# Attention kernel on one core: pair tiles laid out channel, column, token in place of channel, token, column

## The chip, the cores and the metric

The kernel runs on one core of one Trainium2 chip. The metric is the device time of one execution in microseconds. The engines are TensorE (PE in the rows, its weight loads PEld), VectorE (DVE), ScalarE (ACT), GpSimd (POOL) and SyncE (SP, which here only issues the transfers).

## What is computed

The input x has the shape (16, 128, 256, 64): batch, channel, height, width. It is normalized in 32 groups of 4 channels; then three 1x1 convolutions with ReLU give q, k and v; for each sample and each of the 64 columns there is softmax attention over the 256 positions of the column; a fourth 1x1 convolution with ReLU follows, and x is added. Cut to what matters:

```python
q = relu(conv1x1(gn(x), wq) + bq).transpose(0, 3, 2, 1)      # k and v alike
attn = einsum('bwhc,bwgc->bwhg', q, k) / sqrt(C)
out = einsum('bwhg,bwgc->bwhc', softmax(attn), v).transpose(0, 3, 2, 1)
x = x + relu(conv1x1(out, wfc) + bfc)
```

## The kernel before

One whole sample lies in SBUF, 128 channels on the partitions and 256 x 64 float32 values behind each other, token (height) by token: the 64 columns of a token are neighbours. Two such buffers `x_sample` alternate; SP stores a finished sample and loads the next but one into the same buffer.

The work goes by pairs of columns (PAIR = 2): 32 pairs in a sample, N = 512 steps in all, in one software pipeline. A pair is 512 values on each partition. On each engine the order of instructions is written out by hand in a function `step(i, ...)`, and semaphores tie the engines. In step i the kernel works on v and the scores of pair i, on q and k of pair i+1, on the transposed probabilities and the attention output of pair i-1, on the last convolution of pair i-2, and on the normalized input `xn` of pair i+3.

To keep float32 accuracy with float16 products, a float32 value is split: `x_hi` is its float16 rounding and `x_lo` the float16 rest, and a product is three matmuls (hi·hi, lo·hi, hi·lo). So it is with q, k and with `o`, the attention output.

What each engine does in a step, in its order:

- PE: 12 matmuls into `vf_ps` (v, 128 columns each), 12 into `s_ps` (scores, 256 each; they wait for `k_lo` and `q_lo` of POOL), 3 into `q_ps` and 3 into `k_ps` (512 each), 8 transposes into `t_ps`, 3 into `vf_ps` (the last convolution), 8 float32 matmuls into `o_ps`. Those made by the helper `product` all stand under L203.
- DVE: L426 reciprocal, L429 two scalings of probabilities, L437 `v`, L443 reciprocal, L448 two row maxima, L452 `o_lo`, L459 `xn` (reads two columns of `x_sample`, writes a dense tile), L464 `k_hi`, L467 `probsT`, then L373 none, one or two statistics instructions for the next sample, then L487 the residual: it adds the result in `q_ps` to two columns of `x_sample` in place.
- ACT: L284 exponentials, L296 `x_hi`, L300 `o_hi`, L305 `q`, L308 `k`, L311 `probsT`, L315 `q_hi`, L319 the last convolution's ReLU.
- POOL: L340 scaling of probabilities (after L443 of DVE), L346 `x_lo`, L350 `k_lo` (after `k_hi` of DVE), L352 `q_lo`.

The statistics of the next sample are 32 L373 instructions spread over 20 of a sample's 32 steps (p = 4 to 23), in the pattern 2, 2, 1, 2, 1 and so on; small instructions that put them together follow in steps 25 to 28 (`aggregate`, `group_means`, `group_variance`, `hand_over`). This is so in 15 of the 16 samples; the last has no next one.

Before the change all tiles of a pair are laid out [channel, token, column], as the columns lie in `x_sample`: the two columns' values of one token are neighbours. Attention works on one column at a time, so its matmuls read these tiles with a step of two elements, while L459 and L487 read and write `x_sample` in runs of two neighbouring float32 values with 64 values from one run to the next. The attention output `o_ps` comes column by column; L300 and L452 put it into `o_hi` and `o_lo` with a step of two.

Of the kernel before, what the change touches and what calls it, by code (L numbers as in the profile page):

```python
# [23 lines left out]
F16 = mybir.dt.float16  # L24
ALU = mybir.AluOpType
# [10 lines left out]
def build(nc, x, wq, bq, wk, bk, wv, bv, wfc, bfc, out):  # L36
# [17 lines left out]
    with ExitStack() as ctx:  # L54
# [9 lines left out]
        X = [sb(f"x_sample{n}", [C, HW]) for n in range(2)]  # L64
        Xhw = [t[:, :].rearrange("c (h w) -> c h w", w=W) for t in X]

        xn = [sb(f"xn{n}", [C, H, PAIR]) for n in range(2)]
        x_hi = [sb(f"x_hi{n}", [C, H, PAIR], F16) for n in range(2)]
        x_lo = [sb(f"x_lo{n}", [C, H, PAIR], F16) for n in range(2)]
        q32, k32 = sb("q32", [C, H, PAIR]), sb("k32", [C, H, PAIR])  # L70
        q_hi, q_lo = sb("q_hi", [C, H, PAIR], F16), sb("q_lo", [C, H, PAIR], F16)
        k_hi, k_lo = sb("k_hi", [C, H, PAIR], F16), sb("k_lo", [C, H, PAIR], F16)
        v_sb = [sb(f"v{n}", [128, PAIR, HALVES, C]) for n in range(2)]
        probs = [[sb(f"probs{n}_w{w}", [128, HALVES, H]) for w in range(PAIR)] for n in range(2)]
        probsT = [sb(f"probsT_w{w}", [128, HALVES, H]) for w in range(PAIR)]
        negmax = [sb(f"negmax_w{w}", [128, HALVES]) for w in range(PAIR)]
        sums = [sb(f"sums_w{w}", [128, HALVES]) for w in range(PAIR)]
        rsum = [sb(f"rsum_w{w}", [128, HALVES]) for w in range(PAIR)]
        o_hi, o_lo = sb("o_hi", [C, H, PAIR], F16), sb("o_lo", [C, H, PAIR], F16)

        ident = sb("ident", [128, 128])
        w_raw = sb("w_raw", [128, 4, C])
# [15 lines left out]
        norm, norm_next = sb("norm", [C, 2]), sb("norm_next", [C, 2])  # L98

        q_ps, k_ps, vf_ps, o_ps = bank("q_ps"), bank("k_ps"), bank("vf_ps"), bank("o_ps")  # L100
        q_hw, k_hw = (t[:, :].rearrange("c (h w) -> c h w", w=PAIR) for t in (q_ps, k_ps))
        f_hw = vf_ps[:, :].rearrange("c (h w) -> c h w", w=PAIR)
        o_wh = o_ps[:, :].rearrange("c (w h) -> c w h", w=PAIR)
        s_ps = [bank(f"s_ps{w}") for w in range(PAIR)]
        t_ps = [bank(f"t_ps{w}") for w in range(PAIR)]
# [93 lines left out]
        @block.tensor  # L199
        def _(pe):  # L200
            def product(psum, pairs):
                for n, (stationary, moving) in enumerate(pairs):
                    last = nc.tensor.matmul(psum, stationary, moving, start=(n == 0), stop=(n == len(pairs) - 1))  # L203
                return last

            def step(i, par):

                nxt = 1 - par
                if live(i):

# [12 lines left out]
                    for w in range(PAIR):
                        wait(pe, exp_done[w], i)
                        for a in range(HALVES):
                            rows = slice(a * 128, (a + 1) * 128)
                            last = product(s_ps[w][:, a * H:(a + 1) * H],
                                           [(q_hi[:, rows, w], k_hi[:, :, w]), (q_hi[:, rows, w], k_lo[:, :, w]),
                                            (q_lo[:, rows, w], k_hi[:, :, w])])
                        last.then_inc(s_in_psum[w], 1)  # L230
                if live(i + 1):


                    wait(pe, x_lo_done, i + 2)
                    wait(pe, res_done, i - 2)
                    for m, psum, ready in ((0, q_hw, q_in_psum), (1, k_hw, k_in_psum)):
                        product(psum, [(wT_hi[:, m, :], x_hi[nxt][:, :, :]), (wT_lo[:, m, :], x_hi[nxt][:, :, :]),
                                       (wT_hi[:, m, :], x_lo[nxt][:, :, :])]).then_inc(ready, 1)
                if live(i - 1):


                    for w in range(PAIR):
                        wait(pe, probs_done[w], i)
                        for a in range(HALVES):
                            for b in range(HALVES):
                                last = nc.tensor.transpose(t_ps[w][:, b * H + a * 128:b * H + (a + 1) * 128],  # L246
                                                           probs[nxt][w][:, a, b * 128:(b + 1) * 128], ident[:, :])
                        last.then_inc(t_in_psum[w], 1)
                if live(i - 2):

                    wait(pe, o_lo_done, i - 1)
                    wait(pe, v_done, min(i + 1, N) if isinstance(i, int) else i + 1)
                    product(f_hw, [(wT_hi[:, 3, :], o_hi[:, :, :]), (wT_lo[:, 3, :], o_hi[:, :, :]),
                                   (wT_hi[:, 3, :], o_lo[:, :, :])]).then_inc(f_in_psum, 1)
                if live(i - 1):

                    if not live(i - 2) or not live(i):
                        wait(pe, v_done, i)
                    for w in range(PAIR):
# [12 lines left out]
            pe.wait_ge(ones_done, 1)
            nc.tensor.matmul(k_ps[:, 0:C], minus_one[:, :], bv_row[:, :], start=True, stop=True).then_inc(wT_in_psum, 1)
            pe.wait_ge(wT_split, 4)
            steps(pe, step, -1, N + 1)

        @block.scalar
        def _(act):
# [9 lines left out]
            def step(i, par):  # L288
# [8 lines left out]
                if live(i - 2):  # L297

                    wait(act, v_in_psum if live(i) else o_in_psum, i + 1 if live(i) else i - 1)
                    nc.scalar.activation(o_hi[:, :, :].rearrange("c h w -> c w h"), o_wh, ACT.Identity,  # L300
                                         bias=b_raw[:, 2:3]).then_inc(o_hi_done, 1)
                if live(i + 1):

                    wait(act, q_in_psum, i + 2)
                    nc.scalar.activation(q32[:, :, :], q_hw, ACT.Relu, bias=bq_scaled[:, :],  # L305
                                         scale=SCALE).then_inc(q32_done, 1)
                    wait(act, k_in_psum, i + 2)
                    nc.scalar.activation(k32[:, :, :], k_hw, ACT.Relu, bias=b_raw[:, 1:2]).then_inc(k32_done, 1)  # L308
# [7 lines left out]
                if live(i - 2):  # L316
                    wait(act, f_in_psum, i - 1)

                    nc.scalar.activation(q_hw, f_hw, ACT.Relu, bias=b_raw[:, 3:4]).then_inc(y_done, 1)  # L319
                if live(i):  # L320
                    softmax_exp(i, par, 0)

# [47 lines left out]
        def _(dve):  # L370
# [48 lines left out]
            def step(i, par, buf, p, measured=None, statistic=None):  # L419
# [29 lines left out]
                                                AX.X, ALU.max, negate=True).then_inc(max_done[w], 1)  # L449
                if live(i - 2):  # L450
                    wait(dve, o_hi_done, i - 1)
                    nc.vector.scalar_tensor_tensor(o_lo[:, :, :].rearrange("c h w -> c w h"), o_wh, b_raw[:, 2:3],  # L452
                                                   o_hi[:, :, :].rearrange("c h w -> c w h"),
                                                   ALU.add, ALU.subtract).then_inc(o_lo_done, 1)
                if live(i + LEAD):
                    ahead = static and p + LEAD >= PAIRS
                    col = (p + LEAD - PAIRS if ahead else p + LEAD) * PAIR
                    wait(dve, x_lo_done, i + 2)
                    nc.vector.tensor_scalar(xn[nxt][:, :, :],  # L459
                                            Xhw[1 - buf if ahead else buf][:, :, bass.ds(col, PAIR)],  # L460
                                            norm[:, 0:1], norm[:, 1:2], ALU.subtract, ALU.mult).then_inc(xn_done, 1)
                if live(i + 1):
                    wait(dve, k32_done, i + 2)
# [101 lines left out]
```

## Time and profile before

| | us |
|---|---|
| median of 3 runs | 3481.54 |
| lowest, highest run | 3479.78, 3482.66 |
| the profiled execution's own time | 3481.28 |
| its span in the profile | 3479.5 |
| busy: PE / DVE / ACT / POOL | 3400.3 / 3259.7 / 3076.8 / 2286.0 |

The profiled execution lies 0.26 us below the median of the runs. Its own time is 1.8 us more than its span. Busy time is the sum of the stretches in which an engine had an instruction; matmuls are pipelined, so that a busy PE need not be at its peak.

### The profile page before, as it was taken

The numbers are of one execution on the slowest core, as the hardware profiler recorded it, in microseconds if no ns is written. First come the engines' busy times: TensorE is split into PE (matmuls) and PEld (weight loads), VectorE is DVE, ScalarE is ACT, GpSimd is POOL, SyncE is SP. The second block draws the span as 40 slices with busy tenths as digits, with TensorE's granted clock in tenths as the row PEclk, the third lists the DMA queues.
The fourth block names the chain that finished last, engine by engine and source line by source line (L and its number), as shares of the span: only waits on it lengthen the run. The fifth ranks groups of instructions, "written<-read, shape, count | busy, mean of one in ns | idle before, by whom it ended". The sixth has DMA issues, their size and how long they took to land.

```text
span 3479.5 us, 75733 instructions
## 1 busy us (share of the span) xinstructions
PE 3400.3 (98%) x25094; PEld 2584.7 (74%) x25094; DVE 3259.7 (94%) x6904; ACT 3076.8 (88%) x7682; POOL 2286.0 (66%) x2070
## 2 busy tenths in 40 slices
PE   5999999999999999999999999999999999999996
PEld 3777777777777777777777777777777777777775
DVE  7999999999999999989999999999999999999885
ACT  4999999899998999989999899998999989999996
POOL 3666666666666666666666666666666666666664
PEclk9999999999999999999999999999999999999998
DMA  4004040040400404013040210403004040040202
GB/s 196 0 0 193 0 178 15 0 193 0 193 0 31 162 0 193 0 70 123 0 193 0 113 81 0 193 0 155 39 0 193 0 193 0 23 170 0 97 0 97
DMA packets 38090, 269.33 MB, mean 77 GB/s; under 512 B 4737, under 2 KB 5250, under 8 KB 5250
## 3 DMA queue, kind: packets, MB, share of 16 engines
q1 hardware_dynamic: 38018, 268.72, 19.5%
q14 instruction: 69, 0.57, 0.0%
q8 instruction: 3, 0.05, 0.0%
HBM read 134.48 MB, written 134.22 MB: 77 GB/s over the span
## 4 chain that ended last, share of the span: by engine, by line
PE 89%; DVE 7%; issue 1%; ACT 1%; POOL 0%; SPq 0%; DMA 0%; DVEq 0%; POOLq 0%; ACTq 0%
PE o_ps L203 24%; PE s_ps L203 19%; PE vf_ps L203 18%; PE t_ps L246 11%; PE q_ps L203 9%; PE k_ps L203 8%; DVE negmax_w L448 1%; DVE o_lo L452 1%; DVE x_sample L487 1%; DVE probsT_w L467 1%; DVE probs_w L429 1%; DVE pieces L373 1%; DVE v L437 0%; ACT q L305 0%; ACT k L308 0%
## 5 line engine op out<-in xcount | busy, mean ns | idle before, releaser
L340 POOL TENSOR_TENSOR probs_w<-probs_w,rsum_w 128x512 f32<-128x512 f32 x512 | 533.1, 1041 | 715.0 <-DVE rsum_w L443 715.0
L203 PE MATMUL o_ps<-probsT_w,v 128*128 128x256 f32 x4096 | 977.6, 381 | 0.5 <-ACT probsT_w L311 0.5
L284 ACT ACTIVATE probs_w<-s_ps,negmax_w 128x256 f32<-128x256 f32 x2048 | 947.6, 493 | 0.0
L203 PEld LDWEIGHTS o_ps<-probsT_w,v 128*128 128x128 f32 x4096 | 735.5, 189 | 206.2 <-ACT probsT_w L311 117.1
L350 POOL TENSOR_TENSOR k_lo<-k,k_hi 128x512 f16<-128x512 f32 x512 | 593.4, 1159 | 414.4 <-DVE k_hi L464 414.4
L448 DVE TENSOR_REDUCE negmax_w<-s_ps 128x2 f32<-128x512 f32 x1024 | 673.3, 679 | 4.0 <-PE s_ps L203 4.0
L305 ACT ACTIVATE q<-q_ps,bq_scaled 128x512 f32<-128x512 f32 x512 | 352.4, 688 | 322.1 <-PE q_ps L203 322.1
L346 POOL TENSOR_TENSOR x_lo<-xn,x_hi 128x512 f16<-128x512 f32 x512 | 596.7, 1166 | 1.6 <-ACT x_hi L296 1.6
L352 POOL TENSOR_TENSOR q_lo<-q,q_hi 128x512 f16<-128x512 f32 x512 | 597.4, 1167 | 0.0
L203 PE MATMUL s_ps<-k_hi,q_hi 128*128 128x256 f16 x2048 | 563.2, 275 | 6.0 <-POOL q_lo L352 5.9
L246 PEld LDWEIGHTS t_ps<-ident,probs_w 128*128 128x128 f32 x4096 | 478.8, 141 | 113.6 <-POOL probs_w L340 13.6
L203 PE MATMUL s_ps<-k_hi,q_lo 128*128 128x256 f16 x2048 | 562.5, 275 | 0.0
L203 PE MATMUL s_ps<-k_lo,q_hi 128*128 128x256 f16 x2048 | 562.3, 275 | 0.0
L246 PE MATMUL t_ps<-ident,probs_w 128*128 128x128 f32 x4096 | 536.0, 273 | 9.0 <-POOL probs_w L340 7.0
L284 ACT ACTIVATION_READ_ACCUMULATOR probs_w<-s_ps,negmax_w 128x1 f32 x2048 | 463.1, 226 | 0.0
L487 DVE TENSOR_TENSOR x_sample<-x_sample,q_ps 128x512 f32<-128x512 f32 (+1 forms) x512 | 368.9, 721 | 83.8 <-ACT q_ps L319 82.0
L300 ACT ACTIVATE o_hi<-o_ps,b_raw 128x512 f16<-128x512 f32 x512 | 434.1, 848 | 1.1 <-PE o_ps L203 1.1
L452 DVE SCALAR_TENSOR_TENSOR o_lo<-o_ps,b_raw,o_hi 128x512 f16<-128x512 f32 x512 | 408.4, 798 | 1.7 <-ACT o_hi L300 1.7
L203 PE MATMUL vf_ps<-wT_hi,x_hi 128*128 128x128 f16 x2048 | 369.5, 219 | 0.0
L203 PE MATMUL vf_ps<-wT_lo,x_hi 128*128 128x128 f16 x2048 | 369.4, 219 | 0.0
L203 PE MATMUL vf_ps<-wT_hi,x_lo 128*128 128x128 f16 x2048 | 369.4, 219 | 0.0
L459 DVE TENSOR_SCALAR xn<-x_sample,norm 128x512 f32<-128x512 f32 (+1 forms) x512 | 361.4, 706 | 1.6 <-POOL x_lo L346 1.5
(67 smaller groups left out, 6856.2 us busy)
## 6 DMA issues: line engine op xcount, KB each, us to landing
x_sample<-in_x SPq DMA_DIRECT2D x128, 1024.0 KB, 7.3
out_x<-x_sample SPq DMA_DIRECT2D x128, 1024.0 KB, 9.4
w_raw<-in_L_conv_wq SPq DMA_DIRECT2D x1, 64.0 KB
w_raw<-in_L_conv_wk SPq DMA_DIRECT2D x1, 64.0 KB
w_raw<-in_L_conv_wv SPq DMA_DIRECT2D x1, 64.0 KB
w_raw<-in_L_conv_wfc SPq DMA_DIRECT2D x1, 64.0 KB
b_raw<-in_L_conv_bq SPq DMA_DIRECT2D x1, 0.5 KB
b_raw<-in_L_conv_bk SPq DMA_DIRECT2D x1, 0.5 KB
```

The source lines that it names most:

```text
L203: last = nc.tensor.matmul(psum, stationary, moving, start=(n == 0), stop=(n == len(pairs) - 1))
L246: last = nc.tensor.transpose(t_ps[w][:, b * H + a * 128:b * H + (a + 1) * 128], probs[nxt][w][:, a, b * 128:(b + 1) * 128], ident[:, :])
L284: last = nc.scalar.activation(probs[par][w][:, a, :], s_ps[w][:, a * H:(a + 1) * H], ACT.Exp, bias=negmax[w][:, a:a + 1], accum_out=sums[w ...
L300: nc.scalar.activation(o_hi[:, :, :].rearrange("c h w -> c w h"), o_wh, ACT.Identity, bias=b_raw[:, 2:3]).then_inc(o_hi_done, 1)
L340: nc.gpsimd.tensor_tensor(probs[nxt][1][:, :, :], probs[nxt][1][:, :, :], rsum[1][:, :].rearrange("p (a o) -> p a o", o=1).to_broadcast([1 ...
L346: nc.gpsimd.tensor_tensor(x_lo[par][:, :, :], xn[par][:, :, :], x_hi[par][:, :, :], ALU.subtract).then_inc(x_lo_done, 1)
L350: nc.gpsimd.tensor_tensor(k_lo[:, :, :], k32[:, :, :], k_hi[:, :, :], ALU.subtract).then_inc(k_lo_done, 1)
L352: nc.gpsimd.tensor_tensor(q_lo[:, :, :], q32[:, :, :], q_hi[:, :, :], ALU.subtract).then_inc(q_lo_done, 1)
L448: nc.vector.tensor_reduce(negmax[w][:, :], s_ps[w][:, :].rearrange("p (a g) -> p a g", g=H), AX.X, ALU.max, negate=True).then_inc(max_done ...
L452: nc.vector.scalar_tensor_tensor(o_lo[:, :, :].rearrange("c h w -> c w h"), o_wh, b_raw[:, 2:3], o_hi[:, :, :].rearrange("c h w -> c w h") ...
L459: nc.vector.tensor_scalar(xn[nxt][:, :, :], Xhw[1 - buf if ahead else buf][:, :, bass.ds(col, PAIR)], norm[:, 0:1], norm[:, 1:2], ALU.subt ...
L487: nc.vector.tensor_tensor(place, place, q_hw, ALU.add).then_inc(res_done, 1)
```

## The change

All tiles of a pair (`xn`, `x_hi`, `x_lo`, `q32`, `k32`, `q_hi`, `q_lo`, `k_hi`, `k_lo`, `o_hi`, `o_lo`, and the views of `q_ps`, `k_ps` and `vf_ps`) become [channel, column, token]. Inside a tile a column's 256 tokens are then neighbours. `x_sample` keeps its layout, so that L459 and L487 now walk it with the column outermost: 256 single float32 values, each 64 values from the last, and this twice.

```diff
-        xn = [sb(f"xn{n}", [C, H, PAIR]) for n in range(2)]
+        xn = [sb(f"xn{n}", [C, PAIR, H]) for n in range(2)]
...
-        o_hi, o_lo = sb("o_hi", [C, H, PAIR], F16), sb("o_lo", [C, H, PAIR], F16)
+        o_hi, o_lo = sb("o_hi", [C, PAIR, H], F16), sb("o_lo", [C, PAIR, H], F16)
...
-                                       [(x_hi[par][:, tok, w], wT_hi[:, 2, :]), (x_hi[par][:, tok, w], wT_lo[:, 2, :]),
-                                        (x_lo[par][:, tok, w], wT_hi[:, 2, :])])
+                                       [(x_hi[par][:, w, tok], wT_hi[:, 2, :]), (x_hi[par][:, w, tok], wT_lo[:, 2, :]),
+                                        (x_lo[par][:, w, tok], wT_hi[:, 2, :])])
...
-                                           [(q_hi[:, rows, w], k_hi[:, :, w]), (q_hi[:, rows, w], k_lo[:, :, w]),
-                                            (q_lo[:, rows, w], k_hi[:, :, w])])
+                                           [(q_hi[:, w, rows], k_hi[:, w, :]), (q_hi[:, w, rows], k_lo[:, w, :]),
+                                            (q_lo[:, w, rows], k_hi[:, w, :])])
...
-                    nc.scalar.activation(o_hi[:, :, :].rearrange("c h w -> c w h"), o_wh, ACT.Identity,
+                    nc.scalar.activation(o_hi[:, :, :], o_wh, ACT.Identity,
...
-                    nc.vector.scalar_tensor_tensor(o_lo[:, :, :].rearrange("c h w -> c w h"), o_wh, b_raw[:, 2:3],
-                                                   o_hi[:, :, :].rearrange("c h w -> c w h"),
+                    nc.vector.scalar_tensor_tensor(o_lo[:, :, :], o_wh, b_raw[:, 2:3],
+                                                   o_hi[:, :, :],
...
-                                            Xhw[1 - buf if ahead else buf][:, :, bass.ds(col, PAIR)],
+                                            Xhw[1 - buf if ahead else buf][:, :, bass.ds(col, PAIR)].rearrange("c h w -> c w h"),
...
-                    place = Xhw[1 - buf if behind else buf][:, :, bass.ds(col, PAIR)]
+                    place = Xhw[1 - buf if behind else buf][:, :, bass.ds(col, PAIR)].rearrange("c h w -> c w h")
                     wait(dve, y_done, i - 1)
-                    nc.vector.tensor_tensor(place, place, q_hw, ALU.add).then_inc(res_done, 1)
+                    nc.vector.tensor_tensor(place, place, q_wh, ALU.add).then_inc(res_done, 1)
```

No instruction is added, removed or moved on any engine. What stands on VectorE before, from a residual through the `o_lo` and `xn` of the next step (the last figures are the form of the output):

```order
L487 TENSOR_TENSOR x_sample<-x_sample,q_ps 128x256x2
L426 RECIPROCAL rsum_w<-sums_w 128x2
L429 TENSOR_SCALAR probs_w<-probs_w,rsum_w 128x256 x2
L437 TENSOR_TENSOR v<-vf_ps,neg_bv 128x512
L443 RECIPROCAL rsum_w<-sums_w 128x2
L448 TENSOR_REDUCE negmax_w<-s_ps 128x2 x2
L452 SCALAR_TENSOR_TENSOR o_lo<-o_ps,b_raw,o_hi 128x2x256
L459 TENSOR_SCALAR xn<-x_sample,norm 128x512
```

And with the change, at the same place:

```order
L487 TENSOR_TENSOR x_sample<-x_sample,q_ps 128x2x256
L426 RECIPROCAL rsum_w<-sums_w 128x2
L429 TENSOR_SCALAR probs_w<-probs_w,rsum_w 128x256 x2
L437 TENSOR_TENSOR v<-vf_ps,neg_bv 128x512
L443 RECIPROCAL rsum_w<-sums_w 128x2
L448 TENSOR_REDUCE negmax_w<-s_ps 128x2 x2
L452 SCALAR_TENSOR_TENSOR o_lo<-o_ps,b_raw,o_hi 128x512
L459 TENSOR_SCALAR xn<-x_sample,norm 128x512
```

The same instructions stand in the same order; L487 goes from 256 runs of two to two series of 256 singles, L452 from two interleaved series to one dense run. The output of L459 is dense in both; its input changes as that of L487 does.

## Rows read from the trace of the kernel before

**Rows 1.** The page: busy time by engine, and the chain that ended last.

```profile
PE 3400.3 (98%) x25094; PEld 2584.7 (74%) x25094; DVE 3259.7 (94%) x6904; ACT 3076.8 (88%) x7682; POOL 2286.0 (66%) x2070
...
PE 89%; DVE 7%; issue 1%; ACT 1%; POOL 0%; SPq 0%; DMA 0%; DVEq 0%; POOLq 0%; ACTq 0%
```

**Rows 2.** Windows: seven steps without statistics, then steps with them (us, busy, instructions).

```profile
1733.00:1779.00 46.00, 46.00 (x344) 35.24 (x343) 40.25 (x85) 41.86 (x106) 31.03 (x29) 1.00 0.38 142
1779.00:1879.00 100.00, 100.00 (x742) 76.54 (x741) 98.65 (x207) 90.88 (x229) 67.67 (x62) 1.00 0.25 103
```

**Rows 3.** Chain that ended last, 1733 to 1900: start us, us, what.

```profile
1754.85 1.36 PE s_ps L203 x12
1756.21 0.65 PE q_ps L203 x3
...
1761.43 1.36 PE s_ps L203 x12
...
1794.37 1.44 PE s_ps L203 x12
...
1827.38 1.45 PE s_ps L203 x12
```

**Rows 4.** Timeline of DVE through one step with two statistics instructions, and after.

```profile
1784.04 0.75 DVE L459 TENSOR_SCALAR xn<-x_sample,norm 128x512 f32<-128x512 f32 x1
1784.72 0.41 DVE L464 CAST k_hi<-k 128x512 f16<-128x512 f32 x1
...
1785.65 1.27 DVE L373 BATCH_NORM_STATS2 pieces<-x_sample 128x6 f32<-128x512 f32 x2
1786.84 0.72 DVE L487 TENSOR_TENSOR x_sample<-x_sample,q_ps 128x512 f32<-128x512 f32 x1
1787.48 0.15 DVE L426 RECIPROCAL rsum_w<-sums_w 128x2 f32<-128x2 f32 x1
...
1788.80 0.15 DVE L443 RECIPROCAL rsum_w<-sums_w 128x2 f32<-128x2 f32 x1
...
1790.05 0.80 DVE L452 SCALAR_TENSOR_TENSOR o_lo<-o_ps,b_raw,o_hi 128x512 f16<-128x512 f32 x1
1790.74 0.75 DVE L459 TENSOR_SCALAR xn<-x_sample,norm 128x512 f32<-128x512 f32 x1
1791.41 0.41 DVE L464 CAST k_hi<-k 128x512 f16<-128x512 f32 x1
...
1792.35 0.67 DVE L373 BATCH_NORM_STATS2 pieces<-x_sample 128x6 f32<-128x512 f32 x1
```

**Rows 5.** Timeline of POOL beside it.

```profile
1789.03 1.04 POOL L340 TENSOR_TENSOR probs_w<-probs_w,rsum_w 128x512 f32<-128x512 f32 x1 [1.53 <-DVE rsum_w L443]
1790.03 1.17 POOL L346 TENSOR_TENSOR x_lo<-xn,x_hi 128x512 f16<-128x512 f32 x1
```

**Rows 6.** Timelines of POOL and DVE early in the program.

```profile
36.38 2.27 POOL L346 TENSOR_TENSOR x_lo<-xn,x_hi 128x512 f16<-128x512 f32 x2 [1.61 <-ACT x_hi L296]
...
37.57 1.36 DVE L459 TENSOR_SCALAR xn<-x_sample,norm 128x512 f32<-128x512 f32 x1 [1.52 <-POOL x_lo L346]
...
47.43 0.57 DVE L459 TENSOR_SCALAR xn<-x_sample,norm 128x512 f32<-128x512 f32 x1
```

**Rows 7.** Groups of DVE instructions, shapes apart: count, busy us, mean ns.

```profile
L452 DVE SCALAR_TENSOR_TENSOR o_lo<-o_ps,b_raw,o_hi 128x512 f16<-128x512 f32 x512 | 408.4, 798 | 1.7 <-ACT o_hi L300 1.7
...
L437 DVE TENSOR_TENSOR v<-vf_ps,neg_bv 128x512 f32<-128x512 f32 x512 | 348.8, 681 | 0.1
...
L518 DVE COPY neg_bv<-k_ps 128x128 f32<-128x128 f32 x1 | 0.3, 278 | 0.0
```

**Rows 8.** Timeline of DVE: residuals with a wait, before and after the statistics' end.

```profile
1699.56 0.73 DVE L487 TENSOR_TENSOR x_sample<-x_sample,q_ps 128x512 f32<-128x512 f32 x1 [0.53 <-ACT q_ps L319]
...
1733.47 0.73 DVE L487 TENSOR_TENSOR x_sample<-x_sample,q_ps 128x512 f32<-128x512 f32 x1 [0.53 <-ACT q_ps L319]
```

More of the change, by code:

```diff
@@ L65, in build @@
         Xhw = [t[:, :].rearrange("c (h w) -> c h w", w=W) for t in X]
-        xn = [sb(f"xn{n}", [C, H, PAIR]) for n in range(2)]
[L68 to L72, printed above, removed]
+        xn = [sb(f"xn{n}", [C, PAIR, H]) for n in range(2)]
+        x_hi = [sb(f"x_hi{n}", [C, PAIR, H], F16) for n in range(2)]
+        x_lo = [sb(f"x_lo{n}", [C, PAIR, H], F16) for n in range(2)]
+        q32, k32 = sb("q32", [C, PAIR, H]), sb("k32", [C, PAIR, H])
+        q_hi, q_lo = sb("q_hi", [C, PAIR, H], F16), sb("q_lo", [C, PAIR, H], F16)
+        k_hi, k_lo = sb("k_hi", [C, PAIR, H], F16), sb("k_lo", [C, PAIR, H], F16)
         v_sb = [sb(f"v{n}", [128, PAIR, HALVES, C]) for n in range(2)]
@@ L100, in build @@
         q_ps, k_ps, vf_ps, o_ps = bank("q_ps"), bank("k_ps"), bank("vf_ps"), bank("o_ps")
-        q_hw, k_hw = (t[:, :].rearrange("c (h w) -> c h w", w=PAIR) for t in (q_ps, k_ps))
-        f_hw = vf_ps[:, :].rearrange("c (h w) -> c h w", w=PAIR)
+        q_wh, k_wh = (t[:, :].rearrange("c (w h) -> c w h", w=PAIR) for t in (q_ps, k_ps))
+        f_wh = vf_ps[:, :].rearrange("c (w h) -> c w h", w=PAIR)
         o_wh = o_ps[:, :].rearrange("c (w h) -> c w h", w=PAIR)
@@ L235, in step @@
                     wait(pe, res_done, i - 2)
-                    for m, psum, ready in ((0, q_hw, q_in_psum), (1, k_hw, k_in_psum)):
+                    for m, psum, ready in ((0, q_wh, q_in_psum), (1, k_wh, k_in_psum)):
                         product(psum, [(wT_hi[:, m, :], x_hi[nxt][:, :, :]), (wT_lo[:, m, :], x_hi[nxt][:, :, :]),
@@ L252, in step @@
                     wait(pe, v_done, min(i + 1, N) if isinstance(i, int) else i + 1)
-                    product(f_hw, [(wT_hi[:, 3, :], o_hi[:, :, :]), (wT_lo[:, 3, :], o_hi[:, :, :]),
+                    product(f_wh, [(wT_hi[:, 3, :], o_hi[:, :, :]), (wT_lo[:, 3, :], o_hi[:, :, :]),
                                    (wT_hi[:, 3, :], o_lo[:, :, :])]).then_inc(f_in_psum, 1)
@@ L304, in step @@
                     wait(act, q_in_psum, i + 2)
-                    nc.scalar.activation(q32[:, :, :], q_hw, ACT.Relu, bias=bq_scaled[:, :],
+                    nc.scalar.activation(q32[:, :, :], q_wh, ACT.Relu, bias=bq_scaled[:, :],
                                          scale=SCALE).then_inc(q32_done, 1)
                     wait(act, k_in_psum, i + 2)
-                    nc.scalar.activation(k32[:, :, :], k_hw, ACT.Relu, bias=b_raw[:, 1:2]).then_inc(k32_done, 1)
+                    nc.scalar.activation(k32[:, :, :], k_wh, ACT.Relu, bias=b_raw[:, 1:2]).then_inc(k32_done, 1)
                 if live(i - 1):
@@ L317, in step @@
                     wait(act, f_in_psum, i - 1)
-                    nc.scalar.activation(q_hw, f_hw, ACT.Relu, bias=b_raw[:, 3:4]).then_inc(y_done, 1)
+                    nc.scalar.activation(q_wh, f_wh, ACT.Relu, bias=b_raw[:, 3:4]).then_inc(y_done, 1)
                 if live(i):
```

## The prediction

> **What bounds the kernel now.** I read the page first. PE is busy 98% and carries 89% of the chain that ended last, DVE is busy 94% and carries 7% [rows 1]. That alone makes PE the bound, but 94% is an average over two kinds of steps, so I read those apart. In the seven steps without statistics DVE is busy 40.25 us of 46.00, and so has 5.75 / 7 = 0.82 us to spare in each. In the steps with statistics it is busy 98.65 us of 100 [rows 2]: almost nothing. PE is busy all the time in both.
>
> The chain of waits gives the length of a step. Without statistics one scores block follows the other after 1761.43 - 1754.85 = 6.58 us. With statistics five steps take 1827.38 - 1794.37 = 33.01 us, 6.60 each [rows 3]. That is still PE's pace. DVE's own pace there is read from two `xn` starts around a step with two L373: 1790.74 - 1784.04 = 6.70 us [rows 4], with no idle time between. A step with one L373 is 1.27 - 0.67 = 0.60 shorter [rows 4], so 6.10. In the pattern 2, 2, 1, 2, 1 the mean is (3 x 6.70 + 2 x 6.10) / 5 = 6.46. DVE is late by 0.1 us in one step and makes it good in the next. So in 20 of 32 steps the reader should see two engines with hardly 0.14 us between them, PE at 6.60 and DVE at 6.46. What the change takes off PE is worth little there, and what it puts on DVE beyond 0.14 us is paid in full.
>
> **What the change does.** No instruction moves, so all of it is in durations. There are four kinds.
>
> Matmuls that lose a step of two (scores and v). Twelve score matmuls of 256 columns take 1.36 us, 113 ns each; three of 512 columns on dense operands take 0.65, or 108 ns for 256 columns [rows 3]. The stride costs between nothing and 12 x 5 = 0.06 us a step. I take 0.05, as these are the only rows that compare strided and dense columns. It counts only where PE sets the pace.
>
> `o_hi` and `o_lo` become dense. `o_lo` takes 798 ns, while `v`, the same engine with a PSUM and an SBUF input and all dense, takes 681 [rows 7]. So `o_lo` gains up to 0.12 us. I price it at nothing, since what follows it is held by something else, as the next kind shows. `o_hi` on ACT is a write with the same stride, and ACT has slack: 90.88 us of 100 [rows 2].
>
> `xn` (L459). Its row says 0.75 us, but much of that is a wait. It started at 1790.74 while POOL's `x_lo` ran from 1790.03 to 1791.20, and ended at 1791.49, 0.29 after POOL [rows 4, 5]. Early in the program one `xn` that met two `x_lo` (36.38 to 38.65) took 1.36 and ended at 38.93, 0.28 after them; another, with POOL idle, took 0.57 [rows 6]. So `xn` shares a resource with POOL that POOL holds to its end, and the path is L443 on DVE, L340 and L346 on POOL, then `xn`, `k_hi`: 1791.41 - 1788.80 = 2.61 us. A quicker `o_lo` only lets `xn` wait longer. A slower `xn` puts all its extra behind POOL's end, on the path.
>
> The residual (L487): 0.72 us [rows 4] against 681 ns for the dense `v` [rows 7]. Here 256 runs of two, read and written, cost just 0.04 us more than dense data.
>
> With the change both L459 and L487 make 512 single hops in place of 256 runs of two. No row shows a single hop, so I bound it. Lower bound: the surcharge goes by the number of runs and doubles. Then L487 pays another 0.04, and `xn` as much again as it pays over the dense `k_hi`, 0.57 - 0.41 = 0.16 [rows 4, 6]; together 0.20. Upper bound: a run of one costs as much as a run of two does now, so the streaming part doubles. The fixed part of an instruction follows from two dense ones, 681 ns for 512 values and 278 for 128 [rows 7]: (681 - 278) / 384 = 1.05 ns a value, and 0.14 or so fixed; with 0.15 L487 pays another 0.57 and `xn` 0.42; together 0.99. I take three quarters of the upper end, as the 0.16 on `xn` shows that a change of run is not free: L487 +0.44, `xn` +0.31, together 0.75 us a step. This is the largest choice in the forecast.
>
> The Trainium skill has a figure for it. "Vector Engine (DVE) Microarchitecture Reference", § 5.2 Measured stream behaviour on trn2, says that a port keeps its rate only in runs of at least two adjacent 4-byte words, and gives 1.73 ns a column for one source hopping every element against 1.05 for dense, 1.98 with all three streams hopping, and 2.5 for small steps. By it the two together would cost an estimated 0.5 to 1.1 us a step, and the sum would be about 3620 to 3850 us. The present rows agree with its first half: runs of two go at nearly full rate.
>
> **The sum.**
>
> - Steps with statistics, 15 samples x 20 = 300: DVE's pace becomes 6.46 + 0.75 = 7.21 against 6.60 now, +0.61 each: +183 us.
> - The end of the statistics, 15 times: from the residual at 1699.56 to that at 1733.47 are five steps and 33.91 us [rows 8], longer than five PE steps (32.9). DVE waits only at the end, 0.53. So they become 33.91 - 0.53 + 5 x 0.75 = 37.13, +3.2 each: +48 us.
> - The other 137 steps: DVE's 0.82 us to spare [rows 2] just covers 0.75. PE's gain of 0.05 could show (-7 us), but the later `k_hi` makes `k_lo` and `q_lo` on POOL later, for which the scores wait, and that eats it. I take 0. Were the cover gone, each 0.1 us would be 14 us.
>
> Total +231. The profiled execution took 3481.28 us, 0.26 under the median of the runs, so the forecast is 3712 us, 6.6% slower. Each 0.1 us of surcharge is worth 300 x 0.1 + 15 x 0.5 = 37.5 us. The upper bound 0.99 gives 3802, the lower bound 0.20: 300 x 0.06 + 15 x 0.47 = +25, less up to 7, about 3500.
>
> **The rivals.**
>
> 1. Hops are free, and PE's gain is all that is left. For it: the residual pays only 0.04 us for its runs now, and PE is 98% busy. Against it: `xn` uncontended is 0.16 slower than the dense `k_hi`. DVE's 6.46 stays under PE's 6.55, and 512 x 0.05 = 26 us are won: 3455 us, faster. The point from which it decides is a surcharge of about 0.1 us a step. Chance 0.12, a sliver of it within 0.2%.
> 2. The surcharge goes by the count of runs: about 3500 us, slower by 0.5%. The same evidence. Chance 0.06.
> 3. `xn` loses its fast mode. That it waits for POOL, and takes 0.57 where the dense `v` takes 0.68, says that it uses two ports. As a slow one it wouldn't wait for POOL: from L443 to `xn` are 1.94 us, or 1.82 with the quicker `o_lo`; then 0.60 and the 0.40 for hops, so `k_hi` comes 2.8 after L443, against 2.61 + 0.31 = 2.9 in the forecast. That gives 3712 - 0.1 x 375 = about 3675. Chance 0.08. The skill's "VectorE: DVE Perf Modes", § What auto-detection actually checks, lets the fast mode be taken where the outermost counts of source and destination are even, which 2 and 256 are; by it this rival would not happen.
> 4. Hops of read and write add up in L487, or the two ports of `xn`, which now ask for neighbouring words, get in each other's way: L487's upper surcharge taken twice gives 0.99 + 0.57 = 1.56 us, so 3712 + 8.1 x 37.5 = about 4016. No row speaks for it but none excludes it. Chance 0.10.
>
> The forecast itself (surcharge 0.4 to 1.1 us, 3580 to 3845) has 0.64. The range that holds 8 in 10 takes in rival 3 and the near part of rival 4: 3560 to 3870. Faster by over 0.2%, which is about what a measurement of this kernel can tell from no change: 0.11. Within 0.2%: 0.03. Slower: 0.86.
>
> **What would show it.** L487 near 1.16 us and `xn` ending about 0.6 us behind POOL's `x_lo`. DVE busy near 100% in the statistics stretch with PE idle there, waiting for `q_lo` or for `o_lo`, and scores blocks 7.2 us apart; steps without statistics still near 6.6. `o_lo` near 681 ns and score matmuls nearer 109 ns apart. L487 under 0.8 us would make the forecast wrong towards rivals 1 and 2, over 1.4 towards rival 4. If `xn` overlaps POOL's `x_lo` and ends before it, rival 3 holds.

## The result, and the profile after

The changed kernel takes 3756.24 us (median of 4 runs, 3754.61 to 3757.38), the kernel before beside it 3481.51 us. The ratio is 1.0789 (95% interval 1.0771 to 1.0808): 275 us or 7.9% slower. The forecast was 3712 us, with a range of 3560 to 3870.

The page of the changed kernel, busy time by engine and the chain that ended last, against [rows 1]:

```profile
PE 3599.9 (96%) x25094; PEld 2568.9 (68%) x25094; DVE 3638.1 (97%) x6904; ACT 3060.8 (82%) x7682; POOL 2282.3 (61%) x2070
...
DVE 73%; PE 19%; issue 5%; ACT 2%; POOL 0%; SPq 0%; DMA 0%; DVEq 0%; POOLq 0%; ACTq 0%
```

VectorE has taken the chain over: 73% of it, where it was 7%. Its busy time rose by 378 us. PE's busy time rose too, by 200 us, though its matmuls did not get longer: part of their waiting is counted as busy, so the chain is the better witness.

The groups of the changed kernel, shapes apart (count, busy us, mean ns, idle before):

```profile
L487 DVE TENSOR_TENSOR x_sample<-x_sample,q_ps 128x512 f32<-128x512 f32 x486 | 634.4, 1305 | 27.4 <-ACT q_ps L319 23.2
...
L459 DVE TENSOR_SCALAR xn<-x_sample,norm 128x512 f32<-128x512 f32 x486 | 505.9, 1041 | 1.3 <-POOL x_lo L346 1.2
...
L452 DVE SCALAR_TENSOR_TENSOR o_lo<-o_ps,b_raw,o_hi 128x512 f16<-128x512 f32 x512 | 379.4, 741 | 0.8 <-ACT o_hi L300 0.8
L437 DVE TENSOR_TENSOR v<-vf_ps,neg_bv 128x512 f32<-128x512 f32 x512 | 349.4, 682 | 0.2
```

L487 went from 720 to 1305 ns: +0.585 us a step. `o_lo` gained only 0.06 [rows 7].

Timelines of DVE and POOL in the changed kernel, against [rows 4, 5]: a step with two statistics instructions, and `xn` behind GpSimd's `x_lo`.

```profile
1921.65 1.05 DVE L459 TENSOR_SCALAR xn<-x_sample,norm 128x512 f32<-128x512 f32 x1
...
1924.74 1.30 DVE L487 TENSOR_TENSOR x_sample<-x_sample,q_ps 128x512 f32<-128x512 f32 x1
...
1929.20 1.04 DVE L459 TENSOR_SCALAR xn<-x_sample,norm 128x512 f32<-128x512 f32 x1
```

```profile
1920.96 1.16 POOL L346 TENSOR_TENSOR x_lo<-xn,x_hi 128x512 f16<-128x512 f32 x1
```

From `xn` to `xn` are 7.55 us, where it was 6.70. `x_lo` ends at 1922.12 and `xn` at 1922.70, 0.58 behind it where it was 0.29. Early in the program, with GpSimd idle, `xn` takes 0.85 us, where it was 0.57 [rows 6]; this is the timeline of DVE there:

```profile
46.88 0.85 DVE L459 TENSOR_SCALAR xn<-x_sample,norm 128x512 f32<-128x512 f32 x1
```

So the surcharge of `xn` is 0.28 us alone and 0.29 behind `x_lo`, though its row grew by 0.33 on the mean. With L487's 0.585 the two come to 0.865 us a step; the forecast had 0.75.

The scores, PE's timeline of the changed kernel, from the first of the twelve to the first matmul of q:

```profile
1925.49 0.27 PE L203 MATMUL s_ps<-k_hi,q_hi 128*128 128x256 f16 x1
...
1926.80 0.38 PE L203 MATMUL q_ps<-x_hi,wT_hi 128*128 128x512 f16 x1
```

1.31 us for twelve, 109.2 ns each, where it was 113. The gain on PE is there, and it is spent in waiting. Of the waits of the changed kernel (us in total, times, longest), those of PE and of its weight loads on VectorE:

```profile
PEld o_ps L203 <- DVE probsT_w L467: 207.9, 429, 0.6
...
PEld vf_ps L203 <- DVE o_lo L452: 72.9, 233, 2.0
...
PE o_ps L203 <- DVE probsT_w L467: 50.2, 246, 0.2
```

`probsT` stands behind `xn` and `k_hi` on VectorE; it held the weight loads of `o_ps` up 429 times, 0.48 us each, and the matmuls themselves 246 times, 0.2 us each; most of this is in the steps with statistics. The first kind of wait is in part hidden under matmuls that are still running.

### The profile page after: what moved, and what is told of

Same layout as the page of the kernel before. It is cut to its first block, busy times and chain, and to the rows that moved or that the text cites. A ratio compares the mean times of both kernels' runs of the same rounds, so it can differ in the third digit from the quotient of the medians.

```text
span 3753.3 us, 75733 instructions
## 1 busy us (share of the span) xinstructions
PE 3599.9 (96%) x25094; PEld 2568.9 (68%) x25094; DVE 3638.1 (97%) x6904; ACT 3060.8 (82%) x7682; POOL 2282.3 (61%) x2070
## 4 chain that ended last, share of the span: by engine, by line
DVE 73%; PE 19%; issue 5%; ACT 2%; POOL 0%; SPq 0%; DMA 0%; DVEq 0%; POOLq 0%; ACTq 0%
DVE x_sample L487 13%; DVE negmax_w L448 11%; DVE xn L459 9%; DVE pieces L373 8%; DVE o_lo L452 7%; DVE probs_w L429 6%; DVE probsT_w L467 6%; PE o_ps L203 5%; DVE v L437 5%; PE s_ps L203 4%; PE vf_ps L203 4%; DVE k_hi L464 4%; PE t_ps L246 2%; PE q_ps L203 2%; PE k_ps L203 2%
## 5 line engine op out<-in xcount | busy, mean ns | idle before, releaser
L203 PE MATMUL o_ps<-probsT_w,v 128*128 128x256 f32 x4096 | 1071.9, 391 | 50.7 <-DVE probsT_w L467 50.2
L340 POOL TENSOR_TENSOR probs_w<-probs_w,rsum_w 128x512 f32<-128x512 f32 x512 | 532.3, 1040 | 896.2 <-DVE rsum_w L443 896.2
L203 PEld LDWEIGHTS o_ps<-probsT_w,v 128*128 128x128 f32 x4096 | 719.0, 189 | 367.2 <-DVE probsT_w L467 207.9
L305 ACT ACTIVATE q<-q_ps,bq_scaled 128x512 f32<-128x512 f32 x512 | 351.8, 687 | 457.9 <-PE q_ps L203 457.9
L487 DVE TENSOR_TENSOR x_sample<-x_sample,q_ps 128x512 f32<-128x512 f32 (+1 forms) x512 | 668.8, 1306 | 35.3 <-ACT q_ps L319 31.1
L448 DVE TENSOR_REDUCE negmax_w<-s_ps 128x2 f32<-128x512 f32 x1024 | 650.3, 675 | 4.1 <-PE s_ps L203 4.1
L246 PE MATMUL t_ps<-ident,probs_w 128*128 128x128 f32 x4096 | 562.0, 276 | 14.5 <-POOL probs_w L340 13.4
L459 DVE TENSOR_SCALAR xn<-x_sample,norm 128x512 f32<-128x512 f32 (+1 forms) x512 | 533.1, 1041 | 1.3 <-POOL x_lo L346 1.2
L284 ACT ACTIVATION_READ_ACCUMULATOR probs_w<-s_ps,negmax_w 128x1 f32 x2048 | 450.6, 220 | 0.0
L296 ACT ACTIVATE x_hi<-xn 128x512 f16<-128x512 f32 x512 | 324.6, 634 | 137.8 <-PE vf_ps L203 96.9
L319 ACT ACTIVATE q_ps<-vf_ps,b_raw 128x512 f32<-128x512 f32 x512 | 338.7, 662 | 64.3 <-PE vf_ps L203 62.9
L452 DVE SCALAR_TENSOR_TENSOR o_lo<-o_ps,b_raw,o_hi 128x512 f16<-128x512 f32 x512 | 379.4, 741 | 0.8 <-ACT o_hi L300 0.8
```

Source lines behind the costliest of these rows:

```text
L284: last = nc.scalar.activation(probs[par][w][:, a, :], s_ps[w][:, a * H:(a + 1) * H], ACT.Exp, bias=negmax[w][:, a:a + 1], accum_out=sums[w ...
L305: nc.scalar.activation(q32[:, :, :], q_wh, ACT.Relu, bias=bq_scaled[:, :], scale=SCALE).then_inc(q32_done, 1)
L340: nc.gpsimd.tensor_tensor(probs[nxt][1][:, :, :], probs[nxt][1][:, :, :], rsum[1][:, :].rearrange("p (a o) -> p a o", o=1).to_broadcast([1 ...
L448: nc.vector.tensor_reduce(negmax[w][:, :], s_ps[w][:, :].rearrange("p (a g) -> p a g", g=H), AX.X, ALU.max, negate=True).then_inc(max_done ...
L452: nc.vector.scalar_tensor_tensor(o_lo[:, :, :], o_wh, b_raw[:, 2:3], o_hi[:, :, :], ALU.add, ALU.subtract).then_inc(o_lo_done, 1)
L459: nc.vector.tensor_scalar(xn[nxt][:, :, :], Xhw[1 - buf if ahead else buf][:, :, bass.ds(col, PAIR)].rearrange("c h w -> c w h"), norm[:, ...
```

## The experiments

All are timed or profiled beside the kernel before on the same chip (3481.5 to 3483.5 us).

### The residual's order undone

```diff
-                    place = Xhw[1 - buf if behind else buf][:, :, bass.ds(col, PAIR)].rearrange("c h w -> c w h")
+                    place = Xhw[1 - buf if behind else buf][:, :, bass.ds(col, PAIR)]
                     wait(dve, y_done, i - 1)
-                    nc.vector.tensor_tensor(place, place, q_wh, ALU.add).then_inc(res_done, 1)
+                    nc.vector.tensor_tensor(place, place, q_wh.rearrange("c w h -> c h w"), ALU.add).then_inc(res_done, 1)
```

> The changed kernel with L487 alone back in the old order: x_sample in runs of two, and now q_ps is read with a step of 256 values. Theory 1 (the time was lost to single hops on x_sample in VectorE's path, about 375 us per us of surcharge in a step): if hops cost on SBUF only, L487 goes from 1306 to about 750 ns and the time from 3756 by 0.55 x 375 = 206 to about 3550 us. Theory 2 (a single hop costs whatever memory is read, PSUM too): L487 stays above 1000 ns and the time at 3650 or more. Theory 3 (the loss is in xn and its hold on the resource shared with GpSimd, since PE waits for what follows k_hi; the residual lies in slack): less than 60 us come back, 3700 or more, whatever L487 takes.

Measured: 3560.16 us, ratio 1.0222 (1.0204 to 1.0239), L487 at 715 ns. Of the 275 us 196 came back. The group of L487 in this kernel:

```profile
L487 DVE TENSOR_TENSOR x_sample<-x_sample,q_ps 128x512 f32<-128x512 f32 x486 | 347.7, 715 | 45.9 <-ACT q_ps L319 44.4
```

It now jumps 1 KB from value to value in `q_ps`, and that costs nothing. So theory 2 falls, and so does theory 3: the residual isn't in slack. By the 0.59 us that L487 gave back it should have been 0.59 x 375 = 221 us; 25 are missing. The groups show L429 at 390 ns, where the changed kernel has 358:

```profile
L429 DVE TENSOR_SCALAR probs_w<-probs_w,rsum_w 128x256 f32<-128x256 f32 x1024 | 357.5, 390 | 18.1
```

It is a scaling on VectorE. This kernel's timelines of POOL and DVE, behind a step with one statistics instruction, show where it lengthens:

```profile
1835.04 1.17 POOL L352 TENSOR_TENSOR q_lo<-q,q_hi 128x512 f16<-128x512 f32 x1
...
1834.97 0.70 DVE L487 TENSOR_TENSOR x_sample<-x_sample,q_ps 128x512 f32<-128x512 f32 x1
1835.78 0.84 DVE L429 TENSOR_SCALAR probs_w<-probs_w,rsum_w 128x256 f32<-128x256 f32 x2
```

With the short residual back in front of it, L429 meets GpSimd's `q_lo`, which the slower `xn` has made late, and ends 0.41 us behind it: the two instructions take 0.84 us, where they take 0.62 in the changed kernel. This is so in the 8 steps of a sample that follow one statistics instruction; 120 x 0.22 = 26 us is about what is missing. This is read from the trace; no run tested it by itself.

### The order of `xn` undone, and both

```diff
-                    nc.vector.tensor_scalar(xn[nxt][:, :, :],
-                                            Xhw[1 - buf if ahead else buf][:, :, bass.ds(col, PAIR)].rearrange("c h w -> c w h"),
+                    nc.vector.tensor_scalar(xn[nxt][:, :, :].rearrange("c w h -> c h w"),
+                                            Xhw[1 - buf if ahead else buf][:, :, bass.ds(col, PAIR)],
```

> The changed kernel with L459 alone back in the old order: x_sample is read in runs of two, and the dense tile xn is written with a step of 256 values. Theory 1 with reads that cost and writes that don't: xn ends 0.29 us behind the end of x_lo on GpSimd in place of 0.57, and the time falls by 0.28 x 375 = 105 to about 3650 us. Theory 2 (a write hop costs like a read hop): xn ends 0.5 us or more behind, and the time stays within 30 us of 3756. Theory 3 (xn is the main loss): the time falls by 200 or more, to 3550 or less.

Measured: 3698.83 us (ratio 1.0622, 1.0604 to 1.0640), 57 us less than the changed kernel, so between theories 1 and 2. Written in hops, `xn` is hardly quicker than read in hops:

```profile
47.47 0.79 DVE L459 TENSOR_SCALAR xn<-x_sample,norm 128x512 f32<-128x512 f32 x1
```

0.79 us alone, against 0.85 and 0.57. Behind `x_lo` it looks like this, from the timelines of POOL and DVE of this kernel:

```profile
1905.06 1.16 POOL L346 TENSOR_TENSOR x_lo<-xn,x_hi 128x512 f16<-128x512 f32 x1
...
1905.74 1.03 DVE L459 TENSOR_SCALAR xn<-x_sample,norm 128x512 f32<-128x512 f32 x1
1906.56 0.46 DVE L464 CAST k_hi<-k 128x512 f16<-128x512 f32 x1
```

`xn` ended at 1906.77, 0.55 behind the end of `x_lo` at 1906.22, but `k_hi` started only 0.34 behind it. Before the change `k_hi` started 0.21 behind [rows 4, 5], and in the changed kernel 0.49, by its timelines:

```profile
1900.94 1.16 POOL L346 TENSOR_TENSOR x_lo<-xn,x_hi 128x512 f16<-128x512 f32 x1
...
1902.59 0.41 DVE L464 CAST k_hi<-k 128x512 f16<-128x512 f32 x1
```

On the path 0.15 us were saved. At the forecast's price, 375 us for each us, that is 56 of the 57.

> The changed kernel with both L459 and L487 back in the old order; the hops are now on xn (writes) and on q_ps (reads), and all matmuls read dense operands. Theory 1 with hops that cost on reads of SBUF only: PE sets the pace again and keeps its gain of 12 x 4.1 ns = 0.05 us a step, 3455 us, 0.8% under the kernel before. Theory 2 (hops cost everywhere): 3600 or more. If it comes out near 3481 the gain on PE is not worth anything on the path.

Measured: 3506.57 us, ratio 1.0067 (1.0050 to 1.0084): not the 3455 of hops that cost on reads alone. The writes of `xn` keep 0.14 us on the path (`k_hi` starts 0.35 behind the end of `x_lo`, where it was 0.21), and L429 takes 381 ns on the mean, against 360 before the change. With statistics a step takes 6.69 us, against 6.61 in the kernel before. In the last sample, which has none, it is another matter: from its statistics' end, L397's last row, to the end of the span this kernel takes 281.7 us, the kernel before 283.4.

### The residual's order changed alone, in the kernel before

```diff
-                    place = Xhw[1 - buf if behind else buf][:, :, bass.ds(col, PAIR)]
+                    place = Xhw[1 - buf if behind else buf][:, :, bass.ds(col, PAIR)].rearrange("c h w -> c w h")
                     wait(dve, y_done, i - 1)
-                    nc.vector.tensor_tensor(place, place, q_hw, ALU.add).then_inc(res_done, 1)
+                    nc.vector.tensor_tensor(place, place, q_hw.rearrange("c h w -> c w h"), ALU.add).then_inc(res_done, 1)
```

> The kernel before with the order of L487 alone changed to column outermost, as in the change; q_ps is read with a step of two. All tiles and all else stay. Theory 1: L487 takes about 1300 ns (0.585 more). Steps with statistics go to 6.46 + 0.585 = 7.05 us against 6.60, 300 x 0.45 = 135 us, and the statistics' ends cost 15 x (5 x 0.585 - 0.53) = 36 us: about 3652 us. Theory 3 (the residual lies in slack, xn is what counts): within 30 us of 3481.

Measured: 3652.19 us, ratio 1.0485 (1.0467 to 1.0502), L487 at 1322 ns. Theory 1 gave 3652; theory 3 is out. One line of the change, without any of its tiles, makes 169 of the 275 us.

### What a hop costs: read, write, and the step

Four variants of the changed kernel, one run each. In each, L487's source or destination in `x_sample` is replaced by a dense tile. The first:

```diff
+        dense = sb("dense", [C, PAIR, H])
...
-                    nc.vector.tensor_tensor(place, place, q_wh, ALU.add).then_inc(res_done, 1)
+                    nc.vector.tensor_tensor(dense[:, :, :], place, q_wh, ALU.add).then_inc(res_done, 1)
```

> The changed kernel, in which L487 reads x_sample in single hops but writes its sum to a dense tile of its own; x_sample isn't updated, so this leaves out the residual in the output. It is for the duration of L487: if the read hop pays all of it, 1306 ns as in the change; if reads and writes each pay a part that adds up, about 1000; if writes pay it, 720. The time follows by 375 us per us.

The second reads the tile, filled with zeros, and writes `place`: `tensor_tensor(place, dense[:, :, :], q_wh, ALU.add)`.

> The changed kernel, in which L487 reads a dense tile of zeros in place of x_sample and writes its sum to x_sample in single hops; the output lacks the input x. If writes pay in full and reads in parallel with them, 1306 ns; if they add, 1000; if reads alone pay, 720 ns.

The groups of both (the added line makes L487 to L488):

```profile
L488 DVE TENSOR_TENSOR dense<-x_sample,q_ps 128x512 f32<-128x512 f32 x512 | 533.4, 1042 | 50.8 <-ACT q_ps L320 48.5
```

```profile
L488 DVE TENSOR_TENSOR x_sample<-dense,q_ps 128x512 f32<-128x512 f32 x486 | 507.6, 1044 | 40.7 <-ACT q_ps L320 37.8
```

A hop costs the same on a read and on a write, +0.32 us for 512, and the two nearly add: 720, 1042 or 1044, 1305. The times were 3651.87 and 3634.16 us; by 0.26 x 375 = 98 under 3756 it would have been 3658. The second lies 24 us below that, and nothing here shows why.

> As the one that reads in hops and writes dense, with a step of 62 values in place of 64 (the values are other ones than the kernel needs; the residual is left out of the output). If the step of 256 bytes, a power of two, makes neighbouring accesses collide, L487 comes down by 100 ns or more against the run with a step of 64; if each single hop costs by itself, it takes the same within 20 ns.

> As the run with a step of 62 values, which took 1113 ns for L487 against 1042 with 64, now with a step of 63 (residual left out of the output, other values read). If the price of a hop depends on how the step falls on the memory, it is again another value; if 62 was odd one out, 1042 as with 64. Either way a power of two is not what costs, if it is 1042 or more.

These two read with another step and write the dense tile:

```diff
-                    place = Xhw[1 - buf if behind else buf][:, :, bass.ds(col, PAIR)].rearrange("c h w -> c w h")
+                    flat = X[1 - buf if behind else buf][:, bass.ds(col, 62 * H)]
+                    place = flat.rearrange("c (h w) -> c w h", w=62)[:, 0:PAIR, :]
```

The groups of both (62 first; two added lines make L487 to L489):

```profile
L489 DVE TENSOR_TENSOR dense<-x_sample,q_ps 128x512 f32<-128x512 f32 x512 | 570.0, 1113 | 47.2 <-ACT q_ps L320 45.7
```

```profile
L489 DVE TENSOR_TENSOR dense<-x_sample,q_ps 128x512 f32<-128x512 f32 x512 | 551.6, 1077 | 49.4 <-ACT q_ps L320 47.6
```

1113 and 1077 ns, against 1042 with a step of 64. The step of 256 bytes is the cheapest of these three, so the loss isn't a collision of a power of two. Why the three differ stays open.

### Is part of `xn`'s row a wait for GpSimd?

```diff
                 if live(i + 1):
                     wait(pool, k_hi_done, i + 2)
...
+                if live(i + 2):
+                    wait(pool, x_hi_done, i + 3)
+                    nc.gpsimd.tensor_tensor(x_lo[par][:, :, :], xn[par][:, :, :], x_hi[par][:, :, :],
+                                            ALU.subtract).then_inc(x_lo_done, 1)
```

The same four lines are taken out ahead of `k_lo`.

> The kernel before, in which GpSimd does L346 (x_lo) after L350 and L352 (k_lo, q_lo) in place of ahead of them; nothing else changes. It tests whether part of the row of xn is a wait for GpSimd. Theory 1 (a VectorE instruction in its fast mode can't start while a GpSimd instruction runs, to that one's end): L459 finds GpSimd idle and falls from 706 to about 570 ns, and the wait moves to the next fast one, L429, which now meets x_lo: its mean of 360 ns rises by 200 or more, DVE gets slower in the steps with statistics, and the time rises to 3550 or more. Rival (the 706 ns are xn's own work on x_sample, the meeting of the ends was chance): L459 and L429 keep their means within 20 ns, and the time stays within 15 us of 3482.

Measured: 3752.91 us, ratio 1.0775 (1.0756 to 1.0795). The groups of this kernel:

```profile
L429 DVE TENSOR_SCALAR probs_w<-probs_w,rsum_w 128x256 f32<-128x256 f32 x1024 | 781.9, 803 | 18.0
...
L459 DVE TENSOR_SCALAR xn<-x_sample,norm 128x512 f32<-128x512 f32 x486 | 275.1, 566 | 1.5 <-POOL x_lo L351 1.5
```

`xn` falls from 706 to 566 ns, its time alone early in the program [rows 6], and L429 rises from 360 to 803. Its timelines of POOL and DVE:

```profile
1763.78 1.16 POOL L351 TENSOR_TENSOR x_lo<-xn,x_hi 128x512 f16<-128x512 f32 x1
1763.99 1.36 DVE L429 TENSOR_SCALAR probs_w<-probs_w,rsum_w 128x256 f32<-128x256 f32 x2
```

L429, two instructions that take 0.62 alone, ends 0.41 behind `x_lo`. So a VectorE instruction of this kind waits for GpSimd's instruction to end, and the wait is shown within its row, not ahead of it. The rival is out. The move of this one GpSimd instruction costs 271 us, about as much as the whole change.

### A version that keeps the gain and avoids the hops

```diff
-                    nc.scalar.activation(q32[:, :, :], q_hw, ACT.Relu, bias=bq_scaled[:, :],
+                    nc.scalar.activation(q32[:, :, :], q_hw.rearrange("c h w -> c w h"), ACT.Relu, bias=bq_scaled[:, :],
...
-                    nc.scalar.activation(q_hw, f_hw, ACT.Relu, bias=b_raw[:, 3:4]).then_inc(y_done, 1)
+                    nc.scalar.activation(q_hw.rearrange("c h w -> c w h"), f_wh, ACT.Relu, bias=b_raw[:, 3:4]).then_inc(y_done, 1)
```

L308 (`k32`) is changed like L305; the tiles of q, k and o are as in the change, those of x as before it.

> A candidate for the best of both: xn, x_hi, x_lo and x_sample's walks (L459, L487) stay as before the change, in runs of two; q32, k32, q_hi, q_lo, k_hi, k_lo, o_hi, o_lo and the last convolution are column by column as in the change. ScalarE turns the order while it empties PSUM: L305 and L308 read q_ps and k_ps with a step of two, L319 writes q_ps with a step of two. Theory 1 (steps in PSUM are free on ScalarE as they were for VectorE's read in L487): the scores keep their gain, 12 x 4.1 ns = 0.05 us in each of 512 steps, o_lo saves 0.06 on VectorE, 3483 - 25 = about 3458 us. Rival (a stepped access costs ScalarE 0.17 us as it did in o_hi, 848 against 675 ns, wherever it is): L305, L308 and L319 take about 0.85 us each, k_hi comes later by 0.3 and the time is 3483 or more, up to 3540.

Measured: 3466.84 us, ratio 0.9955 (0.9941 to 0.9968): 0.4% faster than the kernel before, a small gain but outside the interval. Two groups of this kernel on ACT:

```profile
L305 ACT ACTIVATE q<-q_ps,bq_scaled 128x512 f32<-128x512 f32 x512 | 352.2, 688 | 383.4 <-PE q_ps L203 383.4
...
L319 ACT ACTIVATE q_ps<-vf_ps,b_raw 128x512 f32<-128x512 f32 x512 | 338.7, 662 | 19.0 <-PE vf_ps L203 19.0
```

Both took as long before the change (688 and 661 ns): a step of two in PSUM is free for ScalarE, and the rival falls. The gain is 15 us in place of 25. The chain of this kernel, from a stretch without and one with statistics (start, us, what), shows why:

```profile
1747.62 1.31 PE s_ps L203 x12
1754.15 1.31 PE s_ps L203 x12
...
1786.87 1.47 PE s_ps L203 x12
...
1819.78 1.46 PE s_ps L203 x12
```

Without statistics a step takes 6.53 us in place of 6.58. With them it takes (1819.78 - 1786.87) / 5 = 6.58 in place of 6.60 [rows 3]; a block of 1.47 holds a wait. 212 x 0.05 + 300 x 0.02 is 17 us.

## Why the prediction was right, and where it was off

**The bound.** DVE's own pace of 6.46 us in 300 steps, hidden 0.14 us under PE's, was the hinge, and it held: with the residual alone changed, the time came out at the 3652 us that this reading gives.

**The surcharge.** The choice of three quarters of the upper end was the largest in the forecast. The sum was 0.75 for 0.865 measured. In its parts L487 was set at 0.44 and measured 0.585, just over the upper bound of 0.57, since read and write both hop and nearly add; that part was mis-sized. `xn` was set at 0.31 and measured 0.28. From the figures of the Trainium skill's "Vector Engine (DVE) Microarchitecture Reference", § 5.2 Measured stream behaviour on trn2, the forecast had estimated 0.5 to 1.1 us a step for the two, and the measured 0.865 lies in it. With the fixed 0.14 us of dense rows taken off, L487 runs at (1042 - 144) / 512 = 1.75 ns a value with one hop, where the Trainium skill has 1.73. With both hops it runs at 2.27, above the 1.98 that the Trainium skill has for three hopping streams; the measurement decides.

**The sum, term by term.** Steps with statistics, from the residual at 1932.28 to that at 1968.81 in the changed kernel:

```profile
1932.28 1.31 DVE L487 TENSOR_TENSOR x_sample<-x_sample,q_ps 128x512 f32<-128x512 f32 x1
...
1968.81 1.31 DVE L487 TENSOR_TENSOR x_sample<-x_sample,q_ps 128x512 f32<-128x512 f32 x1
```

36.53 / 5 = 7.31 us against 6.60, +0.71 where the forecast had +0.61. It is 6.46 + 0.865 within 0.02. From the starts of L487 over the whole trace, the 300 steps take 2191.5 us against 1983.3: +208 us, not 183. The end of the statistics, against [rows 8]:

```profile
1839.65 1.32 DVE L487 TENSOR_TENSOR x_sample<-x_sample,q_ps 128x512 f32<-128x512 f32 x1
...
1876.75 1.30 DVE L487 TENSOR_TENSOR x_sample<-x_sample,q_ps 128x512 f32<-128x512 f32 x1
```

37.10 us, where 37.13 was expected; over all 15 it is +47 us, where 48 were expected. That this term fits is luck. Two errors met: the surcharge was larger than forecast (5 x 0.865 = 4.33 us), and the stretch swallowed 1.1 us of it where 0.53 had been allowed for. What is left, 275 - 208 - 47 = 20 us, belongs to the other 137 steps.

**The steps without statistics** are the step that failed: they were put at no change, as 0.82 us of idle time cover 0.75. They cost 0.14 us each on the mean. Of the 44 us between the forecast's 231 and the measured 275, these steps make 20 and the mis-sized surcharge 25 in the steps with statistics. The last start of L397 in the changed kernel and in the one before:

```profile
L397 DVE BATCH_NORM_AGGREGATE stat<-pieces x16: 974/980/989, 30.3 to 3461.4; 128x2 f32<-128x192 f32 x16
```

```profile
L397 DVE BATCH_NORM_AGGREGATE stat<-pieces x16: 983/986/987, 30.4 to 3196.1; 128x2 f32<-128x192 f32 x16
```

From there to the end of the span are 3753.3 - 3461.4 = 291.9 us against 3479.5 - 3196.1 = 283.4. VectorE still idles there, about 0.3 us ahead of each residual, so its idle time was not used up. What PE waits for is seen in the last sample, from the timelines of DVE, POOL and PE. First the kernel before:

```profile
3243.76 0.73 DVE L487 TENSOR_TENSOR x_sample<-x_sample,q_ps 128x512 f32<-128x512 f32 x1 [0.53 <-ACT q_ps L319]
3256.93 0.73 DVE L487 TENSOR_TENSOR x_sample<-x_sample,q_ps 128x512 f32<-128x512 f32 x1 [0.53 <-ACT q_ps L319]
...
3250.41 1.17 POOL L352 TENSOR_TENSOR q_lo<-q,q_hi 128x512 f16<-128x512 f32 x1
...
3251.74 0.22 PE L203 MATMUL vf_ps<-wT_hi,x_lo 128*128 128x128 f16 x1
3251.80 0.28 PE L203 MATMUL s_ps<-k_hi,q_hi 128*128 128x256 f16 x1
```

And the changed one:

```profile
3525.69 1.32 DVE L487 TENSOR_TENSOR x_sample<-x_sample,q_ps 128x512 f32<-128x512 f32 x1 [0.33 <-ACT q_ps L319]
3539.21 1.33 DVE L487 TENSOR_TENSOR x_sample<-x_sample,q_ps 128x512 f32 x1 [0.32 <-ACT q_ps L319]
...
3532.75 1.16 POOL L352 TENSOR_TENSOR q_lo<-q,q_hi 128x512 f16<-128x512 f32 x1
...
3533.79 0.22 PE L203 MATMUL vf_ps<-wT_hi,x_lo 128*128 128x128 f16 x1
3534.01 0.27 PE L203 MATMUL s_ps<-k_hi,q_hi 128*128 128x256 f16 x1
```

Two steps take 13.52 us in place of 13.17, so 6.76 each in place of 6.59. Before, `q_lo` ended 0.22 us ahead of the first scores matmul, which followed the last one of v after 0.06. Now the scores start 0.22 behind the last matmul of v and 0.10 behind the end of `q_lo`: PE waits some 0.16 us for GpSimd. The path is L487, L443, then L340 and `x_lo` on GpSimd, `xn`, `k_hi`, `k_lo`, `q_lo` and the scores, and it carries both surcharges. Most of VectorE's idle time, 0.53 of 0.82 us, lay ahead of L487, where it waits for ScalarE's L319, and could not cover what comes behind. From the start of L487 to the end of `q_lo` were 7.82 us, and are 8.22. So the idle time behind L487 took up about half of the 0.865, and 0.40 was left, for which this path had 0.22 - 0.10 = 0.12 to spare. The forecast named `k_lo` and `q_lo`, but let them eat no more than PE's gain. This is read from the trace of one sample; no run took it apart. An average over a step doesn't say that the slack lies where the surcharge falls.

With the residual alone changed, the stretch behind L397 takes 288.3 us against 283.4. In the dense layout it takes 281.7 with both walks in the old order, 284.0 with `xn` reading in hops, and 291.9 with both in hops. So the residual makes most of it, and `xn` by itself costs about what PE had gained, as the forecast had it.

**The signs.** L487 near 1.16 us was 1.31; `xn` 0.6 behind `x_lo` was 0.58; scores blocks 7.2 apart were 7.31 by the residuals' starts. `o_lo` near 681 ns was 741: a dense `o_lo` isn't as quick as `v`. In the steps with statistics PE was to wait for `q_lo` or `o_lo`; it waited most for `probsT` of L467, which the forecast had not named, with `o_lo` second. The wait for `q_lo` is there without statistics, where steps were to stay near 6.6 and took 6.76 in the last sample. That a quicker `o_lo` only lets `xn` wait longer held: in the version that avoids the hops, `xn` rose from 708 to 764 ns on the mean.

**The rivals.** Free hops and hops priced by their number are out, by L487 at 1305 ns. That `xn` lost its fast mode is out as well: alone it takes 0.85, less than the 1.04 of an instruction with one hopping stream and one value at a time, and it still ends behind GpSimd. The fourth, hops that add up, is half true: they add in L487, but the whole stays within 1.56 by far.

## What to carry to other kernels

A layout that makes matmul operands dense is worth 4 ns in 113 here; ask first which engine has to turn the order, and let it be turned in PSUM, where the steps tried here were free, not in SBUF, where leaving runs of two for single values cost VectorE 45 to 81% of an instruction. Look for the engine right under the bound in the stretches where it is fullest: its average of 94% hid 300 steps with 0.14 us to spare. Idle time inside a step covers a surcharge only when it lies behind it, on the path that the surcharge lengthens.

## What the runs showed of the hardware

- VectorE, 512 float32 values a partition, with a step of 256 bytes: 720 ns in runs of two (read and write), 1042 with single reads, 1044 with single writes, 1305 with both. Single values 1 KB apart in PSUM: 715.
- Of three steps the power of two is the cheapest: single reads with steps of 62, 63 and 64 values took 1113, 1077 and 1042 ns.
- A VectorE scaling that meets a GpSimd instruction ends 0.29 us (`xn`) or 0.41 us (two of L429) behind that one's end; the wait stands inside its own row. Moving one GpSimd instruction made L429 go from 360 to 803 ns and the kernel 7.8% slower.
- ScalarE: reading PSUM or writing it with a step of two float32 values costs nothing (688 and 662 ns), while a float16 write to SBUF with a step of two cost `o_hi` 848 ns against 675 dense.
